# Second expert layer: router's weights applied to the gated rows, experts summed in PSUM

**Trace summary.** How to read it: one execution, slowest core, us unless ns; L and a number is a source line. 1 busy time by engine, 2 the same in 40 slices (tenths; PEclk the granted TensorE clock), 3 DMA queues, 4 the chain that set the end, 5 groups by cost and what they waited for, 6 DMA issues and landing times.

```text
span 219.0 us, 4527 instructions; the slowest of 8 cores (217.4 to 219.0 us)
## 1 busy us (share of the span) xinstructions
PE 204.7 (93%) x1532; PEld 189.1 (86%) x1532; DVE 159.1 (73%) x387; ACT 124.0 (57%) x302; POOL 135.9 (62%) x135
## 2 busy tenths in 40 slices
PE   7589989999899999999899999999989899999994
PEld 7477668999797799899899999998578889999994
DVE  2565946888877498667999998666395866677665
ACT  2546848566784550546756777668634018776431
POOL 1358989678498699592997799786006330865300
PEclk9999999999999999999999999999999999999999
DMA  5990599961960296044355645654400004170001
GB/s 114 282 283 15 193 295 295 273 208 26 264 256 0 68 295 275 1 134 159 134 160 195 209 167 174 211 196 149 144 0 3 0 0 147 45 245 0 1 3 48
DMA packets 13670, 31.03 MB, mean 142 GB/s; under 512 B 2256, under 2 KB 6736, under 8 KB 13264
## 3 DMA queue, kind: packets, MB, share of 16 engines
q1 hardware_dynamic: 13504, 29.04, 42.1%
q0 software_dynamic: 144, 1.70, 2.2%
HBM read 30.48 MB, written 0.26 MB: 140 GB/s over the span
## 4 chain that ended last, share of the span: by engine, by line
PE 71%; DVE 12%; DMA 6%; POOL 4%; ACT 3%; issue 3%; SPq 0%; DVEq 0%; ACTq 0%; POOLq 0%
PE bank L108 16%; PE bank L110 15%; PE bank L109 15%; DMA a_wo_raw<-in_L_attn_Wo 3%; PE bank L387 3%; DMA a_w_raw<-in_L_attn_W 3%; PE bank L388 3%; PE bank L389 3%; PE bank L1726 3%; PE bank L659 2%; PE bank L482 2%; POOL in_l L124 1%; PE bank L649 1%; DVE a_rc L925 1%; PE bank L1286 1%
## 5 line engine op out<-in xcount | busy, mean ns | idle before, releaser
L124 POOL TENSOR_TENSOR in_l<-in_raw,in_h 128x512 fp32r<-128x512 f32 x26 | 34.7, 1335 | 28.2 <-ACT in_h L120 15.7
L108 PE MATMUL bank<-f_xT_h,in_h 128*128 128x256 f32 (+1 forms) x164 | 46.3, 282 | 0.0
L109 PE MATMUL bank<-f_xT_l,in_h 128*128 128x256 f32 (+1 forms) x164 | 46.2, 282 | 0.0
L110 PE MATMUL bank<-f_xT_h,in_l 128*128 128x256 f32 (+1 forms) x164 | 46.0, 281 | 0.0
L124 POOL TENSOR_TENSOR out_l<-out_raw,out_h 128x512 fp32r<-128x512 f32 x21 | 28.0, 1333 | 8.0 <-ACT out_h L120 8.0
L110 PEld LDWEIGHTS bank<-f_xT_h,in_l 128*128 128x128 f32 (+1 forms) x164 | 30.9, 188 | 0.0
L108 PEld LDWEIGHTS bank<-f_xT_h,in_h 128*128 128x128 f32 (+1 forms) x164 | 30.8, 188 | 0.0
L109 PEld LDWEIGHTS bank<-f_xT_l,in_h 128*128 128x128 f32 (+1 forms) x164 | 30.7, 187 | 0.0
L108 PE MATMUL bank<-out_h,f_h_h 128*128 128x256 f32 (+1 forms) x82 | 23.4, 286 | 0.3 <-issue 0.3
L120 ACT ACTIVATE in_h<-in_raw 128x1024 fp32r<-128x1024 f32 x21 | 22.2, 1056 | 1.8 <-DMA out_raw<-in_L_out 1.8
L120 ACT ACTIVATE f_h_h<-bank 128x256 fp32r<-128x256 f32 (+1 forms) x41 | 15.7, 383 | 12.8 <-DVE bank L1464 12.0
(11 more groups left out here) (214 smaller groups left out, 582.3 us busy)
## 6 DMA issues: line engine op xcount, KB each, us to landing
in_raw<-in_L_in SPq DMA_DIRECT2D x21, 512.0 KB, 3.5
out_raw<-in_L_out SPq DMA_DIRECT2D x21, 256.0 KB, 3.9
taps_sb<-in_taps SPq DMA_DIRECT2D x2, 2048.0 KB, 12.3
a_wo_raw<-in_L_attn_Wo SPq DMA_DIRECT2D x4, 512.0 KB, 8.3
picked<-in_pick POOLq DMA_DIRECT2D x1, 1664.0 KB, 14.0
a_w_raw<-in_L_attn_W SPq DMA_DIRECT2D x4, 384.0 KB, 7.7
a_w_raw<-in_L_attn_W SPq DMA_DIRECT2D x2, 768.0 KB, 7.1
x<-in_x SPq DMA_DIRECT2D x1, 256.0 KB, 2.9
```

What stands on the lines that cost most here:

```text
L108: pe.matmul(out, lh, rh, start=start, stop=False, **more)
L109: pe.matmul(out, lh, rl, start=False, stop=False, **more)
L110: return pe.matmul(out, ll, rh, start=False, stop=stop, **more)
L124: return eng.tensor_tensor(dst, src, hi.bitcast(F32), ALU.subtract)
```

**Starting point.**

- time, median of 3 (lowest to highest): 221.68 us (221.44 to 221.74)
- the profiled execution's own time: 221.08 us
- its span, slowest core (all cores): 219.0 us (217.4 to 219.0)
- busy: PE / PEld / DVE / ACT / POOL: 93% / 86% / 73% / 57% / 62%
- chain that ended last: PE 71%; DVE 12%; DMA 6%; POOL 4%; ACT 3%; issue 3%
- granted TensorE clock, mean of the cores: 0.997 to 1.0

**Task.**

```python
router_logits = jnp.einsum('bsh,he->bse', hidden_states, Wr)       # 8 experts
topk_logits, selected = jax.lax.top_k(router_logits, TOP_K)        # TOP_K = 2
router_probs = jax.nn.softmax(topk_logits, axis=-1)
out = jnp.zeros_like(hidden_states)
for e in range(NUM_EXPERTS):
    w_e = jnp.where(selected == e, router_probs, 0.0).sum(axis=-1, keepdims=True)
    g = jnp.einsum('bsh,hi->bsi', hidden_states, Wg[e])            # 256 -> 256
    g = jnp.clip(jax.nn.silu(g), -SWIGLU_LIMIT, SWIGLU_LIMIT)      # 7.0
    u = jnp.einsum('bsh,hi->bsi', hidden_states, Wu[e])            # 256 -> 256
    h = jnp.einsum('bsi,ih->bsh', g * u, Wd[e])                    # 256 -> 256
    out = out + h * w_e
```

**Patch.** The second layer is brought to the first layer's way. Its routing weights are split in a high and a low part, put in the table `cell`, turned on TensorE into `cellT` (experts on partitions, copied by ScalarE), and, once for each expert, spread over 128 partitions by a matmul with `chosen_row`, a table of ones in the expert's two rows, which GpSimd makes once at the start of the second attention. VectorE multiplies each unit's gated rows by them (`weigh_unit`). The output sums of all experts stay open in one bank per tile, and VectorE adds them to x once (`add_vector`). `weigh_slot` is gone.

```diff
--- before.py
+++ after.py
@@ -74,7 +74,7 @@
 
     index, experts, top, slots, width, shared = 1, 8, 2, 8, 256, 0
     chunks, tail = (128, 128), (128, 128)
-    biased, limit, cells = False, 7.0, None
+    biased, limit, cells = False, 7.0, 2 * 8
 
 
 HIDDEN = 256
@@ -1143,12 +1143,20 @@
         self.b2_h = core.sbuf(ctx, "b2_h", [P, D], F32R)
         self.b2_l = core.sbuf(ctx, "b2_l", [P, D], F32R)
         self.gate_b = core.sbuf(ctx, "gate_b", [P, Layer0.experts])
+        self.chosen_row = core.sbuf(ctx, "chosen_row", [P, Layer1.experts, P], F32R)
         layers = (Layer0, Layer1)
         self.r_raw = [core.sbuf(ctx, f"r_raw{k}", [P, DC, cfg.experts]) for k, cfg in enumerate(layers)]
 
         self.r_both = [core.sbuf(ctx, f"r_both{k}", [P, DC, 2 * cfg.experts], F32R) for k, cfg in enumerate(layers)]
-        self.loaded, self.picks_loaded, self.hi_done, self.lo_done, self.cell_cleared, self.cell_set = core.sems(
-            "consts_", "loaded picks_loaded hi_done lo_done cell_cleared cell_set")
+        self.loaded, self.picks_loaded, self.hi_done, self.lo_done, self.cell_cleared, self.cell_set, self.rows_done = core.sems(
+            "consts_", "loaded picks_loaded hi_done lo_done cell_cleared cell_set rows_done")
+
+    def make_rows(self, pool):
+
+        E = Layer1.experts
+        shape = [P, E, P]
+        pool.tensor_tensor(self.chosen_row[:, :, :], self.core.ident[:, 0:E].unsqueeze(2).to_broadcast(shape),
+                           self.core.ident[:, E:2 * E].unsqueeze(2).to_broadcast(shape), ALU.add).then_inc(self.rows_done, 1)
 
     def clear_cell(self, pool):
 
@@ -1188,9 +1196,9 @@
     def __init__(self, core):
         (self.xt_done, self.xt_hi, self.xt_lo, self.logits_done, self.exp_in, self.exp_done, self.cell_done,
          self.turned, self.cellT_done, self.spread_done, self.silu_done, self.gated,
-         self.h_done, self.h_hi, self.h_lo, self.first_tile, self.weighed) = core.sems(
+         self.h_done, self.h_hi, self.h_lo, self.first_tile) = core.sems(
              "f_", "xt_done xt_hi xt_lo logits_done exp_in exp_done cell_done turned cellT_done spread_done "
-             "silu_done gated h_done h_hi h_lo first_tile weighed")
+             "silu_done gated h_done h_hi h_lo first_tile")
 
 
 def experts(core, ctx, ring, consts, sig, ahead, cfg):
@@ -1214,18 +1222,17 @@
         return bank[k][:, D + o:D + o + B * width].rearrange("p (b e) -> p b e", b=B)
 
     ex, left = apart(6, 0, E), apart(7, 0, KE)
-    prob = apart(7, B * KE, E) if cfg.biased else core.sbuf(ctx, tag + "prob", table)
+    prob = apart(7, B * KE, E)
     eight = core.sbuf(ctx, tag + "eight", [P, B, 8])
     nmax, total, share = (core.sbuf(ctx, tag + n, [P, B]) for n in ("nmax", "total", "share"))
     s = core.sbuf(ctx, tag + "s", [P, 2, T])
     SR = 3
     h_h = core.sbuf(ctx, tag + "h_h", [P, SR, T], F32R)
     h_l = core.sbuf(ctx, tag + "h_l", [P, SR, T], F32R)
-    if cfg.biased:
-        m = core.sbuf(ctx, tag + "m", [P, 2, T])
-        c_h = core.sbuf(ctx, tag + "c_h", table, F32R)
-        cell = core.cell
-        cellT = core.sbuf(ctx, tag + "cellT", [P, T], F32R)
+    m = core.sbuf(ctx, tag + "m", [P, 2, T])
+    c_h = core.sbuf(ctx, tag + "c_h", table, F32R)
+    cell = core.cell
+    cellT = core.sbuf(ctx, tag + "cellT", [P, T], F32R)
 
     ps_sums, ps_c, ps_logits, ps_cells = bank[0:4], bank[4:6], bank[6], bank[7]
     HR = len(ps_sums)
@@ -1233,8 +1240,6 @@
     ps_turned = ps_sums
 
     gated_in = (bank[4], D), (bank[5], D)
-    if not cfg.biased:
-        gated_in = (bank[7], 0), (bank[6], D)
 
     def ps_h(n, R):
         home, first = gated_in[n % 2]
@@ -1246,14 +1251,13 @@
     def ps_u(n, R):
         return ps_sums[n % HR][0:R, T:2 * T]
 
+    def of_unit(n):
+        return ps_c[n % 2][:, 0:T]
+
     def ps_y(slot, b):
 
 
-        if cfg.biased:
-            return bank[6 + b][:, 0:D]
-        if slot == s_end:
-            return (bank[4], ps_sums[(n_end - 3) % HR])[b][:, 0:D]
-        return bank[4 + slot % 2][:, b * D:(b + 1) * D]
+        return bank[6 + b][:, 0:D]
 
     def tensor(pe, fill):
         def turn(b):
@@ -1283,7 +1287,13 @@
 
         def unit_weights(slot, c, R, n):
             wait_from(pe, sig.h_lo, n - 1)
-            pe.matmul(ps_c[n % 2][0:R, 0:T], consts.picked[:, slot, c * P:c * P + R], cellT[:, :], start=True,
+            pe.matmul(of_unit(n)[0:R, :], consts.picked[:, slot, c * P:c * P + R], cellT[:, :], start=True,
+                      stop=True).then_inc(sig.spread_done, 1)
+
+        def slot_weights(slot):
+
+            wait_from(pe, sig.h_done, units_through(slot - 1))
+            pe.matmul(of_unit(n0)[:, :], consts.chosen_row[:, slot - s0, :], cellT[:, :], start=True,
                       stop=True).then_inc(sig.spread_done, 1)
 
         def output_sums(slot, c, R, n):
@@ -1291,16 +1301,10 @@
             pe.wait_ge(sig.h_lo, n + 1)
             ring.out_ready(pe, slot)
             k = slot % ring.SPLIT
-            if cfg.biased:
-                opens, closes = n == n0, n == n_end
-            else:
-                opens, closes = c == 0, c == NC - 1
-                if opens:
-                    wait_from(pe, sig.weighed, slot - s0 - 1)
+            opens, closes = n == n0, n == n_end
             for b in range(B):
                 tile, out = slice(b * S, (b + 1) * S), ps_y(slot, b)
-                own_bank = cfg.biased or slot == s_end
-                clears = opens and (b == 0 or own_bank)
+                clears = opens
                 if cfg.biased and opens:
 
                     for w in (consts.b2_h, consts.b2_l):
@@ -1308,7 +1312,7 @@
                         clears = False
                 last = three_pass(pe, out, (h_h[0:R, n % SR, tile], h_l[0:R, n % SR, tile]),
                                   (ring.out_h[k][0:R, c, :], ring.out_l[k][0:R, c, :]), clears,
-                                  closes and (b == B - 1 or own_bank), skip_group_check=True)
+                                  closes, skip_group_check=True)
                 if n == n_end and b == 0:
                     last.then_inc(sig.first_tile, 1)
             last.then_inc(ring.out_done, 1)
@@ -1322,23 +1326,27 @@
             fill(B + b)
         for unit in units[0:FIRST - 1]:
             hidden_sums(*unit)
+        pe.wait_ge(sig.cell_done, L + 1)
+        for b in range(B):
+            last = pe.transpose(ps_cells[:, b * S:(b + 1) * S], cell[:, b, :], ident[:, :])
+        last.then_inc(sig.turned, 1)
+        hidden_sums(*units[FIRST - 1])
+        pe.wait_ge(sig.cellT_done, L + 1)
         if cfg.biased:
-            pe.wait_ge(sig.cell_done, 1)
-            for b in range(B):
-                last = pe.transpose(ps_cells[:, b * S:(b + 1) * S], cell[:, b, :], ident[:, :])
-            last.then_inc(sig.turned, 1)
-        hidden_sums(*units[FIRST - 1])
-        if cfg.biased:
-            pe.wait_ge(sig.cellT_done, 1)
             pe.wait_ge(consts.picks_loaded, 16)
             for unit in units[0:2]:
                 unit_weights(*unit)
+        else:
+            pe.wait_ge(consts.rows_done, 1)
+            slot_weights(s0)
         hidden_sums(*units[FIRST])
         for i, unit in enumerate(units):
             if FIRST < i + AHEAD < len(units):
                 hidden_sums(*units[i + AHEAD])
             if cfg.biased and i + 2 < len(units):
                 unit_weights(*units[i + 2])
+            if not cfg.biased and unit[1] == NC - 1 and unit[0] < s_end:
+                slot_weights(unit[0] + 1)
             output_sums(*unit)
 
     def scalar(act, keep):
@@ -1354,7 +1362,7 @@
             act.activation(s[0:R, n % 2, :], ps_a(n, R), ACT.Silu, **offset).then_inc(sig.silu_done, 1)
 
         def hidden_hi(slot, c, R, n):
-            act.wait_ge(sig.h_done if cfg.biased else sig.gated, n + 1)
+            act.wait_ge(sig.h_done, n + 1)
             wait_from(act, ring.out_done, n - SR + 1)
             copy_hi(act, h_h[0:R, n % SR, :], ps_h(n, R)).then_inc(sig.h_hi, 1)
 
@@ -1366,9 +1374,8 @@
             last = act.activation(ex[:, b, :], logits[:, b, :], ACT.Exp, bias=nmax[:, b:b + 1], accum_out=total[:, b:b + 1])
         last.then_inc(sig.exp_done, 1)
         silu(*units[0])
-        if cfg.biased:
-            act.wait_ge(sig.turned, 1)
-            copy_hi(act, cellT[:, :], ps_cells[:, 0:T]).then_inc(sig.cellT_done, 1)
+        act.wait_ge(sig.turned, L + 1)
+        copy_hi(act, cellT[:, :], ps_cells[:, 0:T]).then_inc(sig.cellT_done, 1)
         for i, unit in enumerate(units):
             if i + 1 < len(units):
                 silu(*units[i + 1])
@@ -1442,7 +1449,11 @@
                 settle(dve.tensor_tensor(ex[:, :, :], ex[:, :, :], chosen[:, :, :], ALU.mult))
                 settle(dve.tensor_reduce(total[:, :], ex[:, :, :], AX.X, ALU.add))
                 settle(dve.reciprocal(share[:, :], total[:, :]))
+                dve.tensor_tensor(c_h[:, :, :], ex[:, :, :], wide(share[:, :]), ALU.mult)
```

(52 more changed lines are left out.)

**Forecast.** The prediction took TensorE to bound the second expert layer; ten instructions (1.2 us), waits at the start (1.5) and late spreads in the steady part (1.6) add 4.3 us, 221.7 to 226.0; predicted 225.9 us, between 224.0 and 227.3.

**After the run.** Change in run time: +1.4%.

The kernel after takes 224.75 us (median of 4 runs, 224.69 to 225.35) against 221.56 us before (221.36 to 221.74) on the same chip: ratio 1.0145, 95% interval 1.0108 to 1.0183. It is 3.2 us slower, between 2.4 and 4.1 us by the interval. The profiled execution took 224.69 us, with spans of 220.6 to 222.8 us on the 8 cores and a granted clock of 0.997 or more on each.

A forecast was written before the change was run, and what follows sets the result against it.

The forecast's parts named there:

- TensorE bounds the layer, and VectorE's work is a swap off the path: Second expert layer: 271 matmuls pass at 0.1186 us each; VectorE swaps 16 additions (0.48 us) for 16 multiplications (about 0.42 us).
- Ten more TensorE instructions at the pitch of 0.118 us, 1.2 us: Second expert layer: eight spreading matmuls and two table transposes at 0.1186 us add 1.2 us, all on the path.
- 1.5 us of waits at the start: Layer's start: table turned only after the third unit's hidden sums, so units 0 and 1 wait; 1.5 us.
- 0.4 us in each expert whose steady part has a weight split on VectorE, 1.6 us in all: Steady part: 2.6 us of VectorE work behind a spread against 2.13 us of matmuls; four times 0.4, 1.6 us.
- The end stays as it was: End of the second expert layer: unchanged but for an addition shorter by 0.06 us.
- The sum: Whole kernel: 1.2 + 1.5 + 1.6 = 4.3 us, so 221.7 becomes 226.0 us; 225.9 us predicted.

**Why the prediction was right in sum and wrong in two of its steps.**

**The main cause.** TensorE's row of matmuls in the second expert layer, from the start of the first to the start of the last, was full before (34.2 us) and is 3.7 us longer after, while the work taken from VectorE had hidden behind that row and no time came back for it. The 3.7 us are ten more instructions at 0.118 us (1.2 us; put alone into the kernel before, they cost 1.1 us of TensorE's time and made the kernel 0.41% slower), 2.2 us of gaps, 0.9 at the start and 1.4 at the end, and about 0.3 us because TensorE's second matmul behind each gap comes 0.08 us late too. In three of the four gaps TensorE waits for gated rows that wait for the router's weights; in the last, 0.41 us, as its timeline reads, for the last unit's own chain of work. With the table of weights turned one unit earlier the row was 0.77 us shorter, with the last expert's weights spread earlier 0.52, with both 1.33 us, and the kernel was then 0.77% slower than before (0.45 to 1.10), not 1.45% (1.08 to 1.83).

- *TensorE bounds the layer, and VectorE's work is a swap off the path.* Right. The multiplications took 6.8 us where the additions had taken 7.0, and TensorE's row did not get shorter by it anywhere.
- *Ten more TensorE instructions at the pitch of 0.118 us, 1.2 us.* Right: about 1.1 us, measured with idle ones in the kernel before.
- *1.5 us of waits at the start, because the weights are turned, copied and spread late.* The mechanism was right: turning the table earlier removed the waits. The term was too large: the gaps are 0.22 and 0.65 us, and 0.77 us came back. The term leaned on 1.6 us of waits in the first layer, which is another start.
- *0.4 us in each expert whose steady part has a weight split on VectorE, 1.6 us in all.* Wrong: no gap over 0.12 us stands there on any core. The step set 2.6 us of work behind the spread, a sum of durations, against 2.13 us of matmuls that hide it. The timeline of the kernel after has it shorter:

```profile
194.36 1.30 POOL L124 TENSOR_TENSOR out_l<-out_raw,out_h 128x512 fp32r<-128x512 f32 x1
...
195.50 0.28 PE L1296 MATMUL bank<-f_cellT,chosen_row 128*128 128x256 f32 x1
...
195.87 0.43 DVE L1474 TENSOR_TENSOR bank<-f_m,bank 128x256 f32<-128x256 f32 x1 [2.00 <-PE bank L1296]
196.21 0.69 DVE L124 TENSOR_TENSOR in_l<-in_raw,in_h 128x512 fp32r<-128x512 f32 x1
196.81 0.41 DVE L1465 SCALAR_TENSOR_TENSOR f_m<-f_s,bank 128x256 f32<-128x256 f32 x1
197.14 0.42 DVE L124 TENSOR_TENSOR f_h_l<-bank,f_h_h 128x256 fp32r<-128x256 f32 x1
...
197.75 0.28 PE L108 MATMUL bank<-out_h,f_h_h 128*128 128x256 f32 x1
```

  VectorE's instructions start 0.34, 0.60 and 0.33 us apart, before the one ahead has ended, and the split takes 0.69 us and not 1.02, since GpSimd had just ended its own split at 195.66 us. The spread began at 195.50 and the low part ended at 197.56, 2.06 us later; TensorE came to it at 197.75. It was hidden by 0.19 us. The Trainium skill says that it is a held instruction that starts only when every earlier VectorE instruction has finished (VectorE: DVE Perf Modes, "Two Vector instructions with no wait between them"). The starts above, each 0.08 or 0.09 us before the end of the instruction ahead, are those of instructions that are not held.
- *The end stays as it was.* Wrong, and the largest amount left out: gaps of 0.95 and 0.41 us, where the kernel before had one of 0.09. At the end no hidden sums are left, and the last spread has only 6 matmuls between it and the output sum that needs it:

```profile
216.07 0.28 PE L1296 MATMUL bank<-f_cellT,chosen_row 128*128 128x256 f32 x1
...
216.44 0.43 DVE L1474 TENSOR_TENSOR bank<-f_m,bank 128x256 f32<-128x256 f32 x1 [0.45 <-PE bank L1296]
...
216.90 0.38 ACT L120 ACTIVATE f_h_h<-bank 128x256 fp32r<-128x256 f32 x1 [0.97 <-DVE bank L1474]
217.32 0.42 DVE L124 TENSOR_TENSOR f_h_l<-bank,f_h_h 128x256 fp32r<-128x256 f32 x1
...
217.84 0.36 PE L108 MATMUL bank<-out_h,f_h_h 128*128 128x256 f32 x1 [0.80 <-ACT f_h_h L120]
```

  From the spread's start (216.07 us) over the multiplication (216.44), the high part (216.90) and the low part (217.32) to that sum (217.84) it is 1.77 us, of which the spread and the 6 matmuls hide 0.83. Issuing the last spread earlier left 0.40 and 0.42 us. Read from that run's timeline, and not tested by a run of its own: the spread of the expert before it is late too, and from there a unit costs VectorE and ScalarE 1.21 us in turn against TensorE's 0.71.
- *The sum.* 4.3 us were forecast, the row grew by 3.7 and the time by 3.2 us (2.4 to 4.1). 2.2 us too much (0.6 at the start, 1.6 in the middle) stood against 1.4 us missing at the end and 0.3 of slower restarts behind the gaps. The time, 224.75 us for a forecast of 225.9, lies within 224.0 to 227.3 partly by luck, because these offset each other: without the end's 1.4 us, which the forecast left out, it would have been about 223.4 us by subtraction, an estimate, and below the range.

**What to carry to other kernels.**

When one engine's row is full, a change that takes work off another engine, as here off VectorE, gains nothing, and each instruction added to the row costs its pitch; count these first. Then look for waits where the pipeline fills and where it drains: what is hidden by 18 matmuls in the middle has 6 to hide behind at the end, and none at the start until its input has been made. To see whether a chain is hidden, add distances between starts and not durations, and take the durations from moments with the same neighbours at work.

**What the runs showed of the hardware that was not expected.**

- **VectorE's subtraction of two SBUF tensors gets almost nowhere until the GpSimd subtraction that began before it has ended.** With the weighted rows moved from PSUM to SBUF, so that the low part too has both inputs in SBUF, the split begun at 192.65 us ended at 194.08, 0.55 us after GpSimd's instruction (192.07 to 193.53), and the low part begun at 194.34 ended at 195.76, 0.28 us after GpSimd's next (194.21 to 195.48). Alone they take 0.69 and 0.42 us. The split took 1.02 us on average in the kernel before, where GpSimd's instruction had 0.4 to 0.6 us to go in all five; 0.69 after, where GpSimd was idle in four of five; and 1.68 with that move and two spreads in turn, where four of five began 0.1 us behind GpSimd's. In the fifth of the kernel after the order was the other way: VectorE began at 191.31 us and took 0.69, GpSimd began at 191.32 and took 1.83 in place of 1.30. The low part went from 0.42 us with an input in PSUM to 0.62 on average with both inputs in SBUF; instructions with a PSUM input kept 0.41 to 0.43 us all the while. The Trainium skill states the rule (SBUF — State Buffer, "Who interferes with whom"): a VectorE instruction with two SBUF inputs contends with a GpSimd instruction that reads SBUF; one with at most one SBUF input, outside the 2-port perf modes, does not. The rows agree. Moving the weighted rows from PSUM to SBUF lengthened the row of matmuls by 1.9 us.
- **A gap costs more than its length.** Behind each of the four gaps the second matmul starts 0.19 to 0.20 us after the first, in place of 0.12 us. The same 0.20 stands, without a gap, behind the two transposes of the table (186.32 and 186.52 us).
